# Second products of a convolution stage in two halves of 224 columns, with a PSUM bank for each half

## What was changed

The second products of an octet are made in two halves of 224 columns, one after the other, each over all eight groups. Each half has a bank and a semaphore increment of its own, and `combine` runs once for each half. The banks rotate by two an octet; the counts of the semaphores, and the waits on evictions that free the banks, are set accordingly.

```diff
         def hid(octet, i):
-            return banks[(octet + i) % BANKS][:, 0:COLS]
-
-        def acc(octet):
-
-            return banks[(octet + 1) % BANKS]
+            return banks[(2 * octet + i) % BANKS][:, 0:COLS]
+
+        def acc(octet, half):
+
+            return banks[(2 * octet + 2 + half) % BANKS]
+
+        def columns(half):
+            return slice(half * ROW, half * ROW + ROW)
...
             def combine(step, o):
                 octet = 2 * step + o
-                dve.wait_ge(second_done, octet + 1)
                 dve.wait_ge(res_relu, 2 * step + o + 1)
                 if step >= 1:
                     dve.wait_ge(stored[o], 16 * step)
                 c = 2 * place(step)[0] + o
-                nc.vector.scalar_tensor_tensor(res[:, o, :], acc(octet)[:, 0:COLS], pv("out_b")[:, c:c + 1],
-                                               x_res[:, step % 2, o, :], op0=ALU.add, op1=ALU.add)\
-                    .then_inc(comb_done, 1)
+                for half in range(2):
+                    dve.wait_ge(second_done, 2 * octet + half + 1)
+                    nc.vector.scalar_tensor_tensor(res[:, o, columns(half)], acc(octet, half)[:, 0:ROW],
+                                                   pv("out_b")[:, c:c + 1], x_res[:, step % 2, o, columns(half)],
+                                                   op0=ALU.add, op1=ALU.add).then_inc(comb_done, 1)
...
                 for odd in range(2):
                     if octet >= 1:
                         pe.wait_ge(h_act, 4 * (octet - 1) + (4 if odd or wraps else 3))
-                        pe.wait_ge(h_dve, 4 * (octet - 1) + (4 if odd else 3 if wraps else 2))
+                        pe.wait_ge(h_dve, 4 * (octet - 1) + (4 if odd or wraps else 3))
                     if octet >= 2 and odd:
-                        pe.wait_ge(comb_done, octet - 1)
+                        pe.wait_ge(comb_done, 2 * (octet - 1))
                     rest_products(step, o, odd)
...
-                if octet + 1 < OCTETS:
-                    pe.wait_ge(h_act, 4 * octet + 5)
-                    pe.wait_ge(h_dve, 4 * octet + 4)
-                else:
-                    pe.wait_ge(h_act, 4 * octet + 4)
-                    pe.wait_ge(h_dve, 4 * octet + 4)
-                for j in ORDER:
-                    col, slot = (OCT - 1 - j) // 2 * OC, (OCT * octet + order_of(p, o).index(j)) % HB
-                    ins = nc.tensor.matmul(acc(octet)[col:col + OC, 0:COLS], w_out[p % 2][:, o * OCT + j, :],
-                                           h[:, slot, :], start=j % 2 == 0, stop=j % 2 == 1)
-                ins.then_inc(second_done, 1)
+                more = octet + 1 < OCTETS
+                pe.wait_ge(h_act, 4 * octet + 4 + more)
+                pe.wait_ge(h_dve, 4 * octet + 4 + more)
+                for half in range(2):
+                    for j in ORDER:
+                        col, slot = (OCT - 1 - j) // 2 * OC, (OCT * octet + order_of(p, o).index(j)) % HB
+                        ins = nc.tensor.matmul(acc(octet, half)[col:col + OC, 0:ROW], w_out[p % 2][:, o * OCT + j, :],
+                                               h[:, slot, columns(half)], start=j % 2 == 0, stop=j % 2 == 1)
+                    ins.then_inc(second_done, 1)
```

More of the change, by code:

```diff
@@ L763, in wait_h_slot @@
             if n >= HB:
-                engine.wait_ge(second_done, n // OCT - 1)
+                engine.wait_ge(second_done, 2 * (n // OCT) - 2)
         @block.sync
@@ L783, in load_x_res @@
                 if step >= 2:
-                    sync.wait_ge(comb_done, 2 * (step - 2) + 2)
+                    sync.wait_ge(comb_done, 4 * (step - 2) + 4)
                 sync.dma_start(x_res[:, step % 2, :, :], xr_t[:, 2 * p:2 * p + 2, col:col + COLS])\
@@ L804, in load_out @@
                 if p >= 2:
-                    sync.wait_ge(second_done, 2 * CHUNKS * (p - 1))
+                    sync.wait_ge(second_done, 4 * CHUNKS * (p - 1))
                 sync.dma_start(w_out[p % 2][:, :, :], out_w_t[:, p * WPP:(p + 1) * WPP, :]).then_inc(w_out_in, 16)
@@ L809, in store @@
                 p, _, col = place(step)
-                sync.wait_ge(comb_done, 2 * step + o + 1)
+                sync.wait_ge(comb_done, 4 * step + 2 * o + 2)
                 sync.dma_start(out_t[:, 2 * p + o, col:col + COLS], res[:, o, :]).then_inc(stored[o], 16)
```

## What the kernel has to compute

```python
def _L1_conv_ref(x, w1, b1, w2, b2):
    ...
    b, _, h, w = x.shape
    perception = _perceive(x)                      # x and its 8 shifts, zero padded, 9 * 1024 channels
    per_g = perception.reshape(b, M, 9 * C, h, w)  # M = 64 groups of 9 * 16 channels
    hdn = jnp.einsum('bmchw,mdc->bmdhw', per_g, w1) + b1.reshape(1, M, Hd, 1, 1)   # Hd = 128
    hdn = jax.nn.relu(hdn)
    dx = jnp.einsum('bmdhw,mcd->bmchw', hdn, w2) + b2.reshape(1, M, C, 1, 1)       # C = 16
    return x + dx.reshape(b, M * C, h, w)
```

## Baseline

| what | value |
| --- | --- |
| time, median of 3 runs (lowest to highest) | 2976.4 us (2972.25 to 2976.48) |
| profiled execution: its own time, its span | 2983.29 us, 2981.5 us |
| TensorE matmul busy (PE) | 2874.1 us, 96% |
| VectorE busy (DVE), ScalarE busy (ACT) | 1802.7 us (60%), 1461.2 us (49%) |
| second products, L1087: matmuls, busy, mean of one | 3584, 383.0 us, 545 ns |
| rest products, L1017 (with `w_hi`): matmuls, busy | 3584, 387.9 us |
| combination, L949 on VectorE: count, mean of one | 224, 684 ns |

### One profiled run, no edit

One profiled execution on the slowest core, in us unless ns is written; L12 is line 12 of the kernel. 1 busy time (PEld: TensorE's weight loads), 2 busy tenths in 40 slices (PEclk: granted clock), 3 DMA queues, 4 the chain that ended last, 5 costly groups with the idle time before them and its releaser, 6 DMA issues.

```text
span 2981.5 us, 50360 instructions
## 1 busy us (share of the span) xinstructions
PE 2874.1 (96%) x19376; PEld 2206.7 (74%) x19376; DVE 1802.7 (60%) x2696; ACT 1461.2 (49%) x2333; POOL 606.1 (20%) x521
## 2 busy tenths in 40 slices
PE   8999799998999779999999999999999999999999
PEld 7998799997999656666666666666676666666666
DVE  5554533334555566766666666666766666666665
ACT  4443222221666445555555555555555555555553
POOL 0000332321000022222222222222222222222221
PEclk9999899999999889999999999999999999999999
DMA  6553000000445555445445454454554544544542
GB/s 224 185 185 133 10 0 1 1 1 15 173 175 194 206 173 179 159 159 176 152 163 186 158 170 159 156 175 166 170 172 154 169 161 157 172 156 156 169 159 69
DMA packets 250373, 424.72 MB, mean 142 GB/s; under 512 B 17080, under 2 KB 247480, under 8 KB 250040
## 3 DMA queue, kind: packets, MB, share of 16 engines
q1 hardware_dynamic: 250168, 421.93, 41.8%
HBM read 319.09 MB, written 102.78 MB: 141 GB/s over the span
## 4 chain that ended last, share of the span: by engine, by line
PE 64%; issue 1%; DMA 0%; DVE 0%; POOL 0%; SPq 0%; POOLq 0%
PE d_bank L1026 36%; PE d_bank L1017 13%; PE d_bank L1087 12%; PE d_bank L1037 2%; DMA d_y_win<-y_spill 0%; POOL d_v L864 0%; DVE d_w_lo L961 0%; DVE d_y_win L923 0%; DVE d_v L930 0%; DVE d_w_hi L964 0%; SPq L775 0%; SPq L815 0%; DVE d_res L949 0%; SPq L814 0%; POOLq L863 0%
## 5 line engine op out<-in xcount | busy, mean ns | idle before, releaser
L1026 PE MATMUL d_bank<-d_v,d_w_hi 128*128 128x448 f32 x3360 | 1018.5, 373 | 0.0
L907 ACT ACTIVATE d_h<-d_bank,par 128x448 f32<-128x448 f32 x896 | 566.7, 633 | 861.2 <-PE d_bank L1026 703.6
L991 DVE TENSOR_SCALAR d_h<-d_bank,par 128x448 f32<-128x448 f32 x896 | 609.1, 682 | 541.4 <-PE d_bank L1026 483.7
L864 POOL CAST d_v<-d_v 64x896 fp32r<-64x896 f32 x448 | 479.7, 1071 | 1420.2 <-ACT d_x_win L885 1378.1
L1026 PEld LDWEIGHTS d_bank<-d_v,d_w_hi 128*128 128x128 f32 x3360 | 630.9, 188 | 122.1 <-issue 69.4
L1026 PE MATMUL d_bank<-d_v,d_w_lo 128*128 128x448 f32 x1680 | 616.4, 367 | 0.0
L1017 PE MATMUL d_bank<-d_v,d_w_hi 32*128 32x448 f32 x3584 | 387.9, 414 | 58.3 <-POOL d_v L864 39.9
L1017 PEld LDWEIGHTS d_bank<-d_v,d_w_hi 32*128 32x128 f32 x3584 | 185.5, 183 | 302.5 <-issue 299.5
L1087 PE MATMUL d_bank<-d_h,d_w_out 128*32 128x448 f32 x3584 | 383.0, 545 | 0.0
L1026 PEld LDWEIGHTS d_bank<-d_v,d_w_lo 128*128 128x128 f32 x1680 | 316.0, 188 | 23.6
L484 PE MATMUL b_m<-b_v_hi,b_w_hi 128*128 128x448 f32 x672 | 249.4, 371 | 22.0 <-DVE b_v_lo L405 14.5
(11 more groups left out here) (107 smaller groups left out, 3239.3 us busy)
## 6 DMA issues: line engine op xcount, KB each, us to landing
d_x_win<-x_dram SPq DMA_DIRECT2D x84, 672.0 KB, 5.3
d_y_win<-y_spill SPq DMA_DIRECT2D x84, 672.0 KB, 7.0
y_spill<-c_y SPq DMA_DIRECT2D x28, 1792.0 KB, 6.2
d_x_res<-xr_dram SPq DMA_DIRECT2D x112, 448.0 KB, 5.2
out_dram<-d_res SPq DMA_DIRECT2D x224, 224.0 KB, 3.3
a_x<-x_dram SPq DMA_DIRECT2D x27, 1792.0 KB, 7.0
d_y_res<-y_spill SPq DMA_DIRECT2D x112, 112.0 KB
d_x_win<-x_dram SPq DMA_DIRECT2D x28, 448.0 KB, 3.6
```

What stands on the lines that cost most here:

```text
L864: nc.gpsimd.tensor_copy(two_rows_of_tiles(ring[half], WT, 2, r), two_rows_of_tiles(ring[half], tile, 2, r)).then_inc(mix_done, 1)
L907: nc.scalar.activation(h[:, n % HB, :], hid(n // OCT, n % OCT), ACT.Relu, bias=pv("hid_b")[:, k:k + 1]).then_inc(h_act, 1)
L991: nc.vector.tensor_scalar(h[:, n % HB, :], hid(n // OCT, n % OCT), pv("hid_b")[:, k:k + 1], 0.0, ALU.add, ALU.max).then_inc(h_dve, 1)
L1026: ins = nc.tensor.matmul(hid(2 * step + o, order_of(p, o).index(j)), w[p % 2][:, o * OCT + j, :], two_rows(side, tile, r + dr, NB + NB * d ...
```

## Expected

TensorE was taken to bound the last stage, pausing for the combination inside the rest products. 0.19 us saved less 0.07 us for halved matmuls gave 0.12 us per octet, times 224: 27 us less, 2949 us, range 2926 to 2982.

## Measured

The edit saved 1.6% of the run time.

| | before | after |
| --- | --- | --- |
| median (runs) | 2974.32 us (4) | 2926.86 us (4), lowest 2923.88, highest 2929.71 |
| ratio, 95% interval | | 0.9841 (0.9827 to 0.9854) |
| span of the profiled execution | 2981.5 us | 2922.7 us |

What follows compares the result with a forecast made beforehand.

Steps and rivals of the forecast that it cites:

- TensorE's wait for the combination ends last at this place: Inside the rest products: the odd ones' weight loads wait for the combination, coming 0.11 us after it ends.
- some 0.42 us per octet are lost in that wait: Odd rest products' loads came at 2008.81; without the wait on the combination, at about 2008.39.
- the combination gets 0.19 us shorter: On VectorE after the second products: 224 columns left at about 0.84 ns each, about 0.50 us for 0.69 us.
- the halved matmuls cost likeliest 0.07 us per octet: Second products on TensorE: 32 half-length matmuls for 16, their loads mostly hidden; estimate 0 to 0.15 us per octet.
- The way to the other side: Second products' eight quads each cost 0.05 us more, 0.40 us per octet; 47 us more, 3023 us; slower 0.17.
- VectorE's added time falls into its idle time: On VectorE in the last stage: the time added by the split combination fits its idle time; no cost counted.
- The sum of 0.12 us per octet, 27 us, 2949 us: Last stage: 0.19 gained less 0.07 lost per octet, times 224; faster by over 0.2% given 0.74.

## Looking back

### Why the prediction was right, and where its terms were off

The main cause of the 47.5 us: when the second products of an octet (8 groups; the last stage has 224 octets) end, only 224 columns are left to combine, 0.45 us and not 0.68 us, and TensorE's rest products with odd groups wait for just that. Their weight loads came 0.95 us after the first loads of the rest products before, and 0.71 us after the change, and this recurs octet after octet. With the matmuls, banks and rotation of the change but one combination of 448 columns behind them the kernel took 2999.8 us, and with that combination's waits in the order of the kernel before 2987.74 us. Both are slower than the kernel before, so nothing of the gain is in the matmuls, the banks or the rotation.

- That TensorE's wait for the combination ends last at this place: right. Holding the first half's combination back until all second products were done moved the odd loads by 0.45 us and the kernel from 2926.86 us to 3029.44 us, as much as 224 times 0.45 us.
- That some 0.42 us per octet are lost in that wait: too much as time of TensorE. With the second combination cut to 16 of its columns the wait was gone, and the odd loads came 0.42 us earlier than in the kernel before; but the octet took 8.18 us for 8.53 us, 0.35 us less. The odd quads' matmuls then started 0.20 us after their loads, behind the even ones; in the kernel before they started 0.03 us after them. This 0.42 us did not enter the sum.
- That the combination gets 0.19 us shorter: mis-sized. It measured 684 - 448 = 236 ns less. The forecast took its slope from two lines with the same operation but different operands, 959 ns for 768 columns of a weight tile in place and 0.69 us for 448 columns from a bank, 0.84 ns a column; the combination's two sizes give 236 / 224 = 1.05 ns a column, and the version with 16 columns 215 / 208 = 1.03 ns. The Trainium skill, page "Vector Engine (DVE) Microarchitecture Reference", section "Measured stream behaviour on trn2", gives 1.0417 ns a column for built-in operations of one and two sources, which these rows bear out.
- That the halved matmuls cost likeliest 0.07 us per octet: mis-sized, it is near 0. The second products held TensorE for 1.64 us in the median octet before and 1.65 us after. Between two kernels of one combination each and the same order of waits, which differ in undivided or halved matmuls with their banks and rotation, the stage grew by 2.0 us, 0.01 us per octet. The 32 loads of an octet were done in 1.29 us, inside this time.
- The way to the other side, quads of short fp32 matmuls (four, one on each column tile) that do not hide their loads, did not come: the loads doubled, and the second products took 0.01 us more per octet. The Trainium skill, page "TensorE: Matmul & The Clock Gate", section "The mechanism", says that weight loads overlap with running matmuls only where their row groups differ, and names a background weight buffer as another target with which a load is pulled ahead. Here all tiles take the same 128 rows and differ in their columns, so by the first alone doubling the loads would have cost; the trace does not agree with that, and no run shows whether the second is what hid them.
- That VectorE's added time falls into its idle time: right in most octets. VectorE became busier, 1831.6 us for 1802.7 us, and the first half starts 0.35 us before the rest products' first loads. In six octets, behind 1.22 us of weight preparation on VectorE, it started 0.15 us after them, and the octet took 8.67 us where the median is 8.31 us.
- The sum of 0.12 us per octet, 27 us, 2949 us: the direction and the mechanism held, and the size came out 22 us short of the gain, since the saving was taken too small and the cost too large. That the measured 2926.86 us lies within the stated range, 0.86 us from its lower end, is luck, as these two terms erred the same way. With the measured terms it is 0.236 - 0.01 = 0.23 us, times 224 some 51 us; the last stage became 46.1 us shorter. Some 3 us of the difference are in 14 octets in which VectorE came late to the first half, the six among them.

### What to carry to other kernels

When one engine waits for another's read of a result, only the part of that read left after the result is complete counts: cut the result into parts with a signal each, so that all but the last part is read while the rest is still being made. The reading engine must also be free in time: here it is by 0.04 us in most octets, and in the six where it was busy longest the odd loads came later than before the change, 1.08 us after the first loads for 0.95 us. Look at what the wait costs the waiting engine, not at how late its loads come: here 0.35 of 0.42 us, and the gain ends there. Before cutting, check that the shorter pieces still hide their own fixed work, and take the price of the shorter read from two sizes of like instructions.

### What the runs showed of the hardware

The order in which an instruction's waits are written is not free. In the kernel before, moving the wait that ends last from the first to the last of three, and nothing else, delayed the start of the combination on VectorE by 0.10 us (0.14 to 0.24 us after the rest products' first loads, in the median octet) and the kernel by 0.55% (0.36 to 0.74%), to 2995.2 us. In the changed kernel that wait stands last, too, but its second half starts as early as the combination did before, at 0.14 us. VectorE is busy with the first half until 0.04 us earlier, and the second half has no other wait in front of it. Whether one of these spares it the 0.10 us was not tried.

Two matmul sizes at the same number of columns took nearly the same time: 16 fp32 matmuls of 448 columns on four column tiles held TensorE for 1.64 us, and 32 of 224 columns for 1.65 us. The weight loads, 3584 with 93.6 us of busy time before and 7168 with 209.9 us after, were hidden.
